# Moving the gate's multiplication and the cleaning of expert results into the experts' stage

## The diff under test

The slots' rows get a 257th element. `route` writes each row's share there, in `acc[:, :, D]`, and scatters straight from `acc`, all indices at once, with no staging copies. In `experts`, ScalarE multiplies each unit's results by the shares that came with the rows, VectorE cleans them in two halves into a buffer `z` of its own, one unit behind, and the store goes out from `z`. The sweep behind only adds the gathered rows. A row that isn't kept now reads the last slot, which no row is sent to. The clearing writes from a tile of 8 x 257 zeros, so that each partition's run is 8,224 bytes instead of 8 runs of 1,024.

```diff
@@ -850,12 +849,13 @@
...
+        if clear is not None:
+            zeros = sb("zeros", [P, 8 * (D + 1)])
...
-            z, low, fine = sb("z", [P, BATCH, D]), sb("low", [P, BATCH, D]), sb("fine", [P, BATCH, D], I32)
...
             def _(pool):
+                if clear is not None:
+                    pool.memset(zeros[:], 0.0).then_inc(s_aux, 1)
...
                 def fetched(b):
-                    ts = tiles_of(b, BATCH)
-                    n = len(ts)
-                    got, zb, lb, fb, rows = y[:, b % GOT, 0:n], z[:, 0:n], low[:, 0:n], fine[:, 0:n], X[:, ts.start:ts.stop, :]
-                    v.wait_ge(s_share, ts.stop)
-                    if b:
-                        v.wait_ge(*ready[tiles_of(b - 1, BATCH).stop - 1])
-                    st(v.tensor_scalar(zb, got, FMAX, 10000.0, ALU.is_gt, ALU.mult))
-                    st(v.tensor_scalar(lb, got, -FMAX, 10000.0, ALU.is_lt, ALU.mult))
-                    st(v.tensor_scalar(fb, got, 0.0, 0.0, ALU.mult, ALU.is_equal))
-                    st.wait()
-                    st(v.tensor_tensor(zb, zb, lb, ALU.subtract))
-                    c.hold(v, *st.point())
-                    st(v.copy_predicated(zb, fb, got))
-                    st.wait()
-                    st(v.tensor_tensor(rows, rows, zb, ALU.add))
-                    for t in ts:
+                    ts = span_of(b, BATCH)
+                    n = ts.stop - ts.start
+                    c.hold(v, s_got[b % GOT], sum(len(tiles_of(x, BATCH)) for x in range(b % GOT, b + 1, GOT)) * 16)
+                    st(v.tensor_tensor(X[:, ts, :], X[:, ts, :], y[:, b % GOT, 0:n], ALU.add))
+                    for t in tiles_of(b, BATCH):
...
                 if clear is not None:
                     for n in range(SLOTS // 1024):
-                        act.dma_start(clear[n * 1024:(n + 1) * 1024, :].rearrange("(p a) d -> p a d", p=P),
-                                      K.zero[:].unsqueeze(1).to_broadcast([P, 8, D])).then_inc(s_clear, 16)
+                        if n == 0:
+                            act.wait_ge(s_aux, 1)
+                        act.dma_start(clear[n * 1024:(n + 1) * 1024, :].rearrange("(p a) d -> p (a d)", p=P), zeros[:]).then_inc(s_clear, 16)
...
-                def shared(b):
-                    ts = tiles_of(b, BATCH)
-                    c.hold(act, s_got[b % GOT], sum(len(tiles_of(x, BATCH)) for x in range(b % GOT, b + 1, GOT)) * 16)
-                    for j, t in enumerate(ts):
-                        act.activation(y[:, b % GOT, j, :], y[:, b % GOT, j, :], ACT.Copy, scale=K.share[:, t:t + 1]).then_inc(s_share, 1)
...
@@ -1482,21 +1464,15 @@
...
-                st(v.tensor_tensor(slot[:], slot[:], kept[:], ALU.mult))
+                v.tensor_tensor(acc[:, :, D], mx[:], kept[:], ALU.mult).then_inc(s_stage, 1)
                 st.wait()
                 st(v.tensor_tensor(send[:], send[:], kept[:], ALU.mult))
+                st.wait()
+                st(v.tensor_scalar(slot[:], send[:], float(SLOTS), float(SLOTS - 1), ALU.add, ALU.min))
+                v.tensor_scalar(idx[:], send[:], float(SLOTS), None, ALU.add).then_inc(s_stage, 1)
+                st.wait()
                 st(v.tensor_copy(K.slot[:], slot[:]))
-                st(v.tensor_tensor(K.share[:], mx[:], kept[:], ALU.mult))
-                st.wait()
-                st(v.tensor_scalar(send[:], send[:], float(SLOTS), None, ALU.add))
-                st.wait()
-
-                def seven(j, s, i):
-                    if not early(j):
-                        v.wait_ge(s_sent[s], i * 16 * C)
-                    v.tensor_copy(idx[:, s], send[:, at(j * C, C)]).then_inc(s_stage, 1)
-                    v.tensor_copy(stage[:, s], H[:, at(j * C, C), :]).then_inc(s_stage, 1)
-                tiles(seven, v, T // C)
+                st.wait()
 
...
-                def seven(j, s, i):
-                    c.hold(pool, s_stage, (j + 1) * 2)
-                    for k in range(C):
-                        pool.indirect_dma_start(out=slot_rows, out_offset=bass.IndirectOffsetOnAxis(ap=idx[:, s, k:k + 1], axis=0),
-                                                in_=stage[:, s, k, :], in_offset=None, bounds_check=SLOTS - 1,
-                                                oob_is_err=False).then_inc(s_sent[s], 16)
-                tiles(seven, pool, T // C)
-                for s in range(2):
-                    pool.wait_ge(s_sent[s], 16 * C * ((T // C + 1 - s) // 2))
+                c.hold(pool, s_stage, 2)
+                for t in range(T):
+                    pool.indirect_dma_start(out=slot_rows, out_offset=bass.IndirectOffsetOnAxis(ap=idx[:, t:t + 1], axis=0),
+                                            in_=acc[:, t, 0:D + 1], in_offset=None, bounds_check=SLOTS - 1,
+                                            oob_is_err=False).then_inc(s_sent, 16)
+                pool.wait_ge(s_sent, 16 * T)
...
-        rows, ys = (free[:, 2 * NF * 512 + k * 8 * D:2 * NF * 512 + (k + 1) * 8 * D].rearrange("p (s t d) -> p s t d", s=2, t=4)
-                    for k in range(2))
+        shares = sb("shares", [P, SLOTS // P])
+        z = sb("z", [P, 2, 4, D])
+        part = lambda n, d: free[:, n:n + 8 * d].rearrange("p (s t d) -> p s t d", s=2, t=4)
+        ys, rows = part(2 * NF * 512, D), part(2 * NF * 512 + 8 * D, D + 1)
+        fine = free[:, 2 * NF * 512 + 8 * (2 * D + 1):2 * NF * 512 + 8 * (2 * D + 1) + 2 * D].rearrange("p (t d) -> p t d", t=2).bitcast(I32)
...
                 def store(u, s):
-                    sp.wait_ge(s_ys, (u + 1) * 4)
-                    sp.dma_start(slot_out[at(u * 512, 512), :].rearrange("(t p) d -> p t d", p=P), ys[:, s]).then_inc(s_store[s], 16)
+                    sp.wait_ge(s_clean, (u + 1) * 2)
+                    sp.dma_start(slot_out[at(u * 512, 512), :].rearrange("(t p) d -> p t d", p=P), z[:, s]).then_inc(s_store[s], 16)
...
+                        if not (first(i) and j < 2):
+                            store(u - 2, s)
...
-                store(2 * EXPERTS - 1, 1)
+                for u in range(2 * EXPERTS - 2, 2 * EXPERTS):
+                    store(u, u % 2)
...
+                    act.copy(shares[:, at(u * 4, 4)], rows[:, s, :, D]).then_inc(s_kept, 1)
+
+                def shared(u, s):
+                    c.hold(act, s_kept, u + 1)
+                    c.hold(act, s_ys, (u + 1) * 4)
+                    for t in range(4):
+                        act.activation(ys[:, s, t, :], ys[:, s, t, :], ACT.Copy, scale=shares[:, at(u * 4 + t)]).then_inc(s_share, 1)
...
+                        if not (first(i) and j == 0):
+                            shared(u - 1, 1 - s)
...
+                def clean(u, s):
+                    v.wait_ge(s_share, (u + 1) * 4)
+                    if u >= 2:
+                        v.wait_ge(s_store[s], (u // 2) * 16)
+                    for half in range(2):
+                        got, zb = ys[:, s, 2 * half:2 * half + 2, :], z[:, s, 2 * half:2 * half + 2, :]
+                        if u or half:
+                            v.wait_ge(s_clean, u * 2 + half)
+                        fix(v.tensor_scalar(zb, got, FMAX, None, ALU.is_gt))
+                        fix(v.tensor_scalar(fine, got, 0.0, 0.0, ALU.mult, ALU.is_equal))
+                        fix.wait()
+                        fix(v.scalar_tensor_tensor(zb, got, -FMAX, zb, ALU.is_lt, ALU.subtract))
+                        fix.wait()
+                        fix(v.tensor_scalar(zb, zb, -10000.0, None, ALU.mult))
+                        c.hold(v, *fix.point())
+                        v.copy_predicated(zb, fine, got).then_inc(s_clean, 1)
...
-                            v.wait_ge(s_store[s], (u // 2) * 16)
+                            v.wait_ge(s_clean, (u - 1) * 2)
...
+                        if u:
+                            clean(u - 1, 1 - s)
...
+                clean(2 * EXPERTS - 1, 1)
...
+            norm, slot = c.sb("norm", [P, T]), c.sb("slot", [P, T], I32)
         dram = lambda n, sh, dt=F32: nc.dram_tensor(n, list(sh), dt).ap()
-        slot_rows, slot_out = dram("slot_rows", [SLOTS, D]), dram("slot_out", [SLOTS, D])
+        slot_rows, slot_out = dram("slot_rows", [SLOTS, D + 1]), dram("slot_out", [SLOTS, D])
         table8, table4, table1 = dram("table8", [NPAD, D + 8]), dram("table4", [NPAD, D + 4]), dram("table1", [NPAD, D + 2])
...
```

More of the change, by code:

```diff
@@ L428, in _ @@
                 pool.memset(K.ones[:], 1.0).then_inc(s_zero, 1)
-                pool.memset(K.zero[:], 0.0).then_inc(s_zero, 1)
                 pool.memset(X[:, T - 1, :], 0.0).then_inc(s_zero, 1)
-                pool.wait_ge(s_zero, 4)
+                pool.wait_ge(s_zero, 3)
                 pool.affine_select(out=K.ident[:], in_=K.ident[:], compare_op=ALU.not_equal, fill=1.0, base=0,
@@ L450, in _ @@
                 sp.dma_start(X[:, 0:T - 1, :], a["x"][0:(T - 1) * P, :].rearrange("(t p) d -> p t d", p=P)).then_inc(s_x, 16)
-                sp.wait_ge(s_zero, 4)
```

(35 more changed lines are left out.)

## The program it belongs to

```python
h = layernorm(x)
probs = softmax(h @ gate_w + gate_b)          # 8 experts
idx, prb = argmax(probs), max(probs)
pos = position of the row among the rows of its expert
kept = pos < 977
buf[idx, pos] = h                             # kept rows only, the rest stays zero
ybuf = relu(buf @ w1 + b1) @ w2 + b2          # per expert, 256 -> 1024 -> 256
y = ybuf[idx, min(pos, 976)] * prb * kept
y = nan_to_num(y, nan=0.0, posinf=10000.0, neginf=-10000.0)
x = x + y
```

## Where the time went without the edit

| stretch or group | before |
|---|---|
| median time of 3 runs | 6990.22 us |
| the profiled execution's own time; its span | 6996.39 us; 6994.7 us |
| clearing `slot_rows`, 8 issues on ScalarE's queue, 1024 KB each | 58.66 to 76.77 us |
| DMA share, 58 to 80 us; 80 to 140 us | 0.95; 0.68 to 0.74 |
| scatters (L1518), 49 | 2475.46 to about 2538 us, 0.98 us each and 0.30 us between |
| experts' stage, TensorE busy from 2600 to 3000 us | 399.1 of 400 us |
| gathers in the sweep behind (L910), 49 | 73.7 us busy, mean 1504 ns, from 3026.76 us on |
| multiplication on ScalarE (L1108), 49 tiles | 20.3 us |
| cleaning on VectorE, 7 batches: L955, L956, L957, L959, L961 | 7.7, 7.6, 7.5, 14.2, 15.3 us |
| statistics (L976) and normalisation (L997) on VectorE in that sweep | 16.6 and 17.0 us |

### One profiled run, no edit

One profiled execution on the slowest core, in us unless ns is written; L12 is line 12 of the kernel. 1 busy time (PEld: TensorE's weight loads), 2 busy tenths in 40 slices (PEclk: granted clock), 3 DMA queues, 4 the chain that ended last, 5 costly groups with the idle time before them and its releaser, 6 DMA issues. The chain is left out here.

```text
span 6994.7 us, 110709 instructions
## 1 busy us (share of the span) xinstructions
PE 5554.1 (79%) x24818; PEld 4340.9 (62%) x24819; DVE 4379.7 (63%) x11020; ACT 2355.0 (34%) x7943; POOL 4320.0 (62%) x4554
## 2 busy tenths in 40 slices
PE   4788888788888849957878887787878499999993
PEld 3566666666666626645666666555556477777772
DVE  5777777566666737566777774555556445555457
ACT  3444444422222213334444444222222133332320
POOL 0777777377777320046777774777773477777771
PEclk9788888788888769977777778777776699999985
DMA  5555555655555222224444443444442222222246
GB/s 189 144 147 149 146 149 143 187 144 145 146 145 145 69 86 73 75 75 131 132 134 132 133 132 113 131 133 131 133 131 65 69 56 56 56 53 53 56 53 193
DMA packets 471276, 809.74 MB, mean 116 GB/s; under 512 B 100846, under 2 KB 285669, under 8 KB 470544
## 3 DMA queue, kind: packets, MB, share of 16 engines
q0 software_dynamic: 200032, 468.97, 27.8%
q1 hardware_dynamic: 217744, 288.52, 12.9%
q10 hardware_dynamic: 53296, 50.09, 2.2%
HBM read 704.92 MB, written 103.53 MB: 116 GB/s over the span
## 5 line engine op out<-in xcount | busy, mean ns | idle before, releaser
L1223 POOL DMA_INDIRECT g_ring<-table,g_idx x3328 | 3148.0, 946 | 1045.3 <-issue 978.7
L1309 PE MATMUL g_po<-g_ring,g_M 128*128 128x257 f32 (+3 forms) x8832 | 2628.4, 452 | 567.1 <-DVE g_ring L1387 355.9
L1309 PEld LDWEIGHTS g_po<-g_ring,g_M 128*128 128x128 f32 x8832 | 1807.0, 237 | 1212.0 <-DVE acc L1342 457.8
L1342 DVE TENSOR_TENSOR acc<-acc,g_po 128x257 f32 (+2 forms) x3328 | 1403.2, 422 | 523.5 <-PE g_po L1309 339.0
L1223 POOL DMA_INDIRECT g_ring<-tab_s,g_idx x1088 | 1026.9, 944 | 352.2 <-issue 325.4
L1281 PEld LDWEIGHTS g_pe<-er,g_MT 128*128 128x128 f32 x6720 | 950.0, 222 | 365.1 <-issue 339.1
L1281 PE MATMUL g_pe<-er,g_MT 128*128 x6720 | 937.4, 275 | 248.0 <-DVE g_z L1369 180.7
L1259 ACT ACTIVATE g_ring<-g_ring 128x32 f32<-128x32 f32 (+1 forms) x3328 | 773.0, 321 | 6.8
L1349 DVE TENSOR_TENSOR g_MT<-g_row,g_pc 128x512 f32<-128x512 bf16 (+1 forms) x986 | 743.8, 755 | 11.2 <-DMA g_row<-e1locals 6.1
L1365 DVE TENSOR_TENSOR g_z<-g_ring,g_pe 128x32 f32<-128x32 f32 (+2 forms) x552 | 102.2, 185 | 988.1 <-DMA g_ring<-table,g_idx 609.5
L1324 DVE TENSOR_TENSOR g_M<-g_pc,e1dst_cols 128x512 f32<-128x512 f32 x848 | 581.5, 687 | 5.5 <-ACT g_pc L1235 5.5
(11 more groups left out here) (393 smaller groups left out, 4913.1 us busy)
## 6 DMA issues: line engine op xcount, KB each, us to landing
g_row<-e1locals SPq DMA_DIRECT2D x424, 256.0 KB, 3.5
g_ring<-table,g_idx POOLq DMA_INDIRECT x3328, 2.8
g_row<-e2locals SPq DMA_DIRECT2D x138, 256.0 KB
y_dram<-v_ys SPq DMA_DIRECT2D x64, 384.0 KB
g_ring<-tab_s,g_idx POOLq DMA_INDIRECT x1088, 2.4
m_y<-y_dram ACTq DMA_DIRECT2D x16, 896.0 KB, 11.7
s_hT<-turned_x ACTq DMA_DIRECT2D x94, 128.0 KB
m_y<-y_dram SPq DMA_DIRECT2D x12, 896.0 KB, 11.1
```

Source lines behind the costliest of these rows:

```text
L1223: pool.indirect_dma_start(out=ring[:, r, k, 0:width], out_offset=None, in_=table, in_offset=bass.IndirectOffsetOnAxis(ap=idx[:, r, k:k + 1 ...
L1309: pe.matmul(ps_o[k][:, 0:nr], M[:, r % MB, k, :], ring[:, r, k, 0:nr], start=True, stop=True).then_inc(s_main, 1)
L1342: v.tensor_tensor(a, a, ps_o[k][:, 0:nr], ALU.add).then_inc(s_add, 1)
```

## Measured

New time over old: 0.996, so close to no change.

| | before | with the change |
|---|---|---|
| median, first comparison (6 runs each) | 6992.91 us | 6965.0 us (6956.55 to 6970.2) |
| ratio | 1 | 0.996, 95% interval 0.9947 to 0.9973 |
| profiled execution: own time; span | 6996.39; 6994.7 us | 6970.2; 6968.4 us |

The change saves 27.9 us in this comparison. The two traces can be cut into seven stretches at instructions that both have. Each number is the time from one such start to the next, in one traced execution of each kernel; stretches 2 and 7 are not touched by the change. An eviction is VectorE's addition of the bias, which takes a result out of PSUM.

What follows compares the result with a forecast made beforehand. Each touched stretch had its own bound: ScalarE's clearing issues, GpSimd's scatter issue, TensorE in the experts' stage, VectorE in the sweep behind, then GpSimd's gathers. -8 - 2 + 12 - 45 = -43 us gave 6947 us, range 6931 to 6966.

Steps and rivals of the forecast that it cites:

- The sweep's new limit: Sweep behind the experts: GpSimd's gathers become the limit, 61 us for 49 plus some 1.5 us per batch.
- Plus 3 us to the last addition: End of the sweep behind the experts: 3 us after the gathers, making 73 us in all, 45 us less.
- The experts' tail: End of the experts' stage: VectorE cleans units 14 and 15 before the last store, 12 us more.
- Cleaning beside the sort: Experts' stage: some 5.5 us per 28 us unit fills VectorE within PSUM slack; TensorE waiting (7023 us) had a small chance.
- The clearing: First sweep: shorter clearing issues on ScalarE win half of VectorE's 16.08 us wait for the square root, 8 us less.
- The routing: Routing: the 2.01 us copy ahead of the first scatter goes, 2 us less; scatters stay bound by GpSimd's issue.

Runs made afterwards that it cites:

- second trace: The whole change run and traced once more, unaltered, against the kernel before: 6955.0 us against 6998.42 us, ratio 0.9936.

## Looking back

### Why the prediction was right in its direction and too large in its sum

The measured time is 6965.0 us, 27.9 us under the kernel before; 6947 us and a saving of 43 us were forecast.

The main cause of the gain is that VectorE no longer cleans the gathered rows in the sweep behind the experts. That sweep took 136.1 us from its first gather to its reduction, at 16.8 us per batch of 8 tiles, and takes 100.9 us (97.4 in a second trace), at 12.1 us per batch. With the cleaning back in the sweep, on VectorE, and the multiplication kept in the experts' stage, it took 135.1 us, and the kernel 6982.5 us against 6985.3 for the kernel before beside it: no gain that can be told from noise. With the cleaning left out of the kernel before and nothing else changed, the sweep took 105.6 us and the kernel 33 us less.

Point by point:

- **The sweep's new limit: right.** The forecast was that GpSimd's gathers would set the pace once VectorE had only an addition left, and that their issue would take 61 us plus 1.5 us for each of six or so batches, about 70 us. It took 68.7 us, and VectorE waited for rows before every full batch, 35.0 us in all.
- **"Plus 3 us to the last addition": the step that failed.** The forecast gave the stretch behind the last gather 3 us, and so had 73 us from first gather to last addition's end and a saving of 45 us. It was 81.2 us (78.9 in the second trace). From the end of the last gather's issue to the end of the last addition 12.5 us went by (10.2 in the second): 3.3 us (1.0) until batch 5, the last full one, had landed, then its addition of 2.29 us, the normalisation of batch 4 with 2.67 and the statistics of batch 5 with 2.7 us, all ahead of the last tile's addition in VectorE's program. From there to the reduction it was 19.7 us (18.5) instead of 17.8. The whole stretch therefore gave 35.2 us (38.7) instead of 45. With each normalisation put ahead of the next batch's addition it took 95.6 us. The last addition came no earlier by it, 10.6 us behind the last gather's issue, since the normalisation of batch 5 then stood ahead of it; only the way from there to the reduction was shorter, 15.9 us. So 1.8 to 5.4 us of the stretch are VectorE's order, and what the forecast left out is the work itself that a batch of 8 tiles leaves behind its landing.
- **The experts' tail: right.** Two units of cleaning behind the last eviction were forecast at 12 us; the first gather followed the last eviction by 12.2 us more. With the cleaning left out 10.4 of them vanished; the 1.8 that stayed are ScalarE's multiplication (1.70 us), which the cleaning of unit 14 otherwise hides.
- **Cleaning beside the sort: right.** It was forecast to fill VectorE without making TensorE wait. VectorE's busy time in the fullest 100 us rose to 94.29 us. The time from first scatter to last eviction was 547.5 and 546.2 us with the cleaning in it, 547.0 us without it and 546.2 us in the kernel before.
- **The clearing: right mechanism, a little too large.** It was forecast that shorter issues would free ScalarE earlier, and that half of VectorE's wait would be won. 8 us were forecast and 6.1 measured at the first sweep's reduction; with the clearing changed alone it was 5.6 us. 7.7 us were won where VectorE had waited for ScalarE's square root; behind that ScalarE waited 2.96 us for a store, which it did not before. In the kernel's time this part alone could not be told from nothing (6985.7 against 6985.3 us).
- **The routing: right.** 2 us were forecast for the copy ahead of the first scatter, 2.3 measured.
- **The multiplication** got no term of its own beyond VectorE's pace. With cleaning gone and the multiplication still in the sweep, the stretch was 105.6 us, against 98.2 with both gone: moving the multiplication is worth 1 us while the cleaning stays, and about 7 us once it is gone.

The traces before and after can be cut at instructions that they share into stretches that the change touches and two long ones that it does not. The touched ones together give -30.1 us; of the 12.9 us that this lacks to the forecast's 43, the sweep behind the experts makes 9.8 and the clearing 1.9. The untouched ones were 3.8 us longer than in the kernel before. When the same kernel was timed again, it took 6955.0 against 6998.4 us, a saving of 43 us, with touched stretches that give -34.5 us and untouched ones as long as before; where the rest of that difference lies is not shown. The change itself is thus worth 30 to 35 us by its stretches; that the second comparison met the forecast's number is not its confirmation.

### What to carry to other kernels

A pass over data that one engine makes in a stretch that it limits can be moved to a stretch that another engine limits, even one where it is itself 84% busy, so long as each result buffer has slack; what it costs there is the last units of the pass behind the last result, here 12 us against 35 us won. When the limit moves to transfers, forecast the end of the stretch by what the engine behind them still has to do when the last full batch has landed, in its program's order, and not by the last landing alone: here 9 us of VectorE's work lay there. And with changes of half a per cent, compare stretches that hold the same instructions before believing a difference of medians.

### What the runs showed of the hardware

A wide VectorE addition holds up a gather that GpSimd is issuing. In the sweep after the change the additions run from 3044.59 to 3046.88 us and from 3055.97 to 3058.26 us, and the gathers that met them end at 3047.70 and 3059.08 us, both 0.82 us after the addition's end, with 2.25 and 2.32 us instead of 0.95. The gather that began at 3044.21 us, before the addition, was not held: it took 0.94 us. Neither were gathers issued during the normalisations of 128x256 and the statistics (0.94 us at 3095.59 and at 3098.12 us). The Trainium skill, SBUF — State Buffer, section "SBUF: two separate sides", describes an exclusive lock on the port pair that VectorE and GpSimd share: whichever starts first holds it for the whole instruction, and a VectorE operation with two inputs in SBUF contends in this way with a GpSimd operation that reads SBUF. The trace agrees, since a held gather ends a fixed 0.82 us behind the addition and one that began first is not delayed.

The clearing moves faster after the change. Busy tenths of the DMA engines and rates in 40 slices of the stretch from 58 to 142 us, first of the kernel before (1,024 bytes a run) and then after the change (8,224 bytes):

```profile
DMA  0999999999999167777766666666777776666584
GB/s 23 339 339 342 351 341 340 349 342 340 348 345 324 52 214 246 259 255 254 244 225 224 225 225 226 230 227 225 239 254 258 254 247 227 224 225 226 189 302 144
```

```profile
DMA  0399999999999977666666667777766666666000
GB/s 4 133 431 423 407 423 435 403 415 412 412 360 343 293 264 253 225 224 226 225 225 227 232 223 239 254 254 254 252 228 223 226 224 226 225 205 234 0 0 0
```

While the clearing runs alone it writes about 340 GB/s before and 403 to 435 GB/s after, with the DMA engines at nine tenths or more in both. The Trainium skill, DMA: Bandwidth & Descriptors, section "Why small descriptors are slow (HBM only)", names a fixed overhead for each packet, and holds joining descriptors to be worth it only at 256 bytes and under. The direction agrees with the trace; the size does not, since the rate was still about a fifth higher with 8,224 bytes than with 1,024. The source changed along with the run length, from one row of zeros read eight times to a tile of zeros, and no run here separates the two, so that the longer runs are the cause is not shown.
